# Edge rounds of a graph network: loaded rows in rings of four, segment numbers in 8 bits, and a written-out queue program

### What does this kernel compute?

```python
def _gcn_conv(x, W, b, src, dst, dinv):
    h = x @ W
    norm = dinv[src] * dinv[dst]
    agg = jax.ops.segment_sum(h[src] * norm[:, None], dst, num_segments=x.shape[0])
    agg = agg + (dinv * dinv)[:, None] * h
    return agg + b
x0 = x
x = _l2norm(_gcn_conv(x, W1, b1, src, dst, dinv))
def f(z):
    z1 = _l2norm(_gcn_conv(z, Wf1, bf1, src, dst, dinv))
    return _gcn_conv(z1, Wf2, bf2, src, dst, dinv) + z
k1 = f(x)
k2 = f(x + 0.5 * k1)
k3 = f(x + 0.5 * k2)
k4 = f(x + k3)
x = x + (k1 + 2.0 * k2 + 2.0 * k3 + k4) / 6.0
x = _gcn_conv(x, W2, b2, src, dst, dinv)
return _layernorm(x0 + x)
```

### What was edited?

`B1`, `B2`, `B3` and what lies in them (`RI`, `RO`, `YO`) get four buffers each. The queue program loads them four units ahead; the row constants `RW` keep two buffers, are loaded two units ahead, and are issued after `e_early` of unit u and before the other loads. The program of the queue is no longer a loop over pairs of units, but written out for each of the 50 units of each round. The segment numbers, in DRAM and in `seg_bc`, are uint8 in place of bf16. In round 7 the row of `M0` is written by ScalarE in place of GpSimd. Five semaphores of the dense part are no longer given back at its end.

```diff
--- before.py
+++ after.py
...
-    seg_dram = nc.dram_tensor("seg_dram", (ET, P), bf16).ap()
+    seg_dram = nc.dram_tensor("seg_dram", (ET, P), u8).ap()
...
-            seg_bf = sb("seg_bf", [ET, P], bf16, c)
+            seg_u8 = sb("seg_u8", [ET, P], u8, c)
...
-            seg_bc = sb("seg_bc", [P, ET * P], bf16, c)
+            seg_bc = sb("seg_bc", [P, ET * P], u8, c)
...
-            B1 = [sb(f"B1_{p}", [P, G, H], fp32, c) for p in range(2)]
-            B2 = [sb(f"B2_{p}", [P, G, H], fp32, c) for p in range(2)]
-            B3 = [sb(f"B3_{p}", [P, G, H], fp32, c) for p in range(2)]
+            B1 = [sb(f"B1_{r}", [P, G, H], fp32, c) for r in range(RING)]
+            B2 = [sb(f"B2_{r}", [P, G, H], fp32, c) for r in range(RING)]
+            B3 = [sb(f"B3_{r}", [P, G, H], fp32, c) for r in range(RING)]
...
-            RI = [B1[p][:, :, 0:D] for p in range(2)]
-            RO = [B2[p][:, :, 0:D] for p in range(2)]
+            RI = [B1[r][:, :, 0:D] for r in range(RING)]
+            RO = [B2[r][:, :, 0:D] for r in range(RING)]
...
-            YO = [B2[p][:, :, 0:D] for p in range(2)]
+            YO = [B2[r][:, :, 0:D] for r in range(RING)]
...
-            ri_out = [sem(f"ri_out{p}", c) for p in range(2)]
-            b1_in = [sem(f"b1_in{p}", c) for p in range(2)]
-            b2_in = [sem(f"b2_in{p}", c) for p in range(2)]
-            b3_in = [sem(f"b3_in{p}", c) for p in range(2)]
-            scat = [sem(f"scat{p}", c) for p in range(2)]
+            ri_out = [sem(f"ri_out{r}", c) for r in range(RING)]
+            b1_in = [sem(f"b1_in{r}", c) for r in range(RING)]
+            b2_in = [sem(f"b2_in{r}", c) for r in range(RING)]
+            b3_in = [sem(f"b3_in{r}", c) for r in range(RING)]
+            scat = [sem(f"scat{r}", c) for r in range(RING)]
...
-            POOL_ROW_L = [1, 3, 5, 7]
+            POOL_ROW_L = [1, 3, 5]
...
+            def of_ring(r):
+
+                return len(range(r, UNITS, RING))
+
+            def landed4(layers, s, u, r):
+
+                return (u - r) * (16 // RING) + 16 * (sum(1 for x_ in layers if x_ < s) * of_ring(r) + 1)
...
-                    def loads(u, p):
+                    def loads(u):
+                        r = u % RING
                         if s == 1:
-                            sp.dma_start(RI[p], slot_rows(resid_dram, u, 0)).then_inc(b1_in[p], 16)
+                            sp.dma_start(RI[r], slot_rows(resid_dram, u, 0)).then_inc(b1_in[r], 16)
                         elif s == ROUNDS - 1:
-                            sp.dma_start(RI[p], slot_rows(resid2_dram, u, 0)).then_inc(b1_in[p], 16)
+                            sp.dma_start(RI[r], slot_rows(resid2_dram, u, 0)).then_inc(b1_in[r], 16)
                         elif s in B1_L:
-                            sp.dma_start(B1[p][:, :, :], slot_rows(tables["w1"], u)).then_inc(b1_in[p], 16)
-                        if s in ROW_L:
-                            sp.dma_start(RW[p][0:9].bitcast(fp32), row_dram[bass.ds(u * G, G)].rearrange("g c j -> c g j")).then_inc(rw_in[p], 16)
+                            sp.dma_start(B1[r][:, :, :], slot_rows(tables["w1"], u)).then_inc(b1_in[r], 16)
                         if s in B2_L:
-                            sp.dma_start(B2[p][:, :, :], slot_rows(tables["w2"], u)).then_inc(b2_in[p], 16)
+                            sp.dma_start(B2[r][:, :, :], slot_rows(tables["w2"], u)).then_inc(b2_in[r], 16)
                         if s == 7:
-                            sp.dma_start(B3[p][:, :, :], slot_rows(tables["w3"], u)).then_inc(b3_in[p], 16)
-
-                    def stores(u, p):
+                            sp.dma_start(B3[r][:, :, :], slot_rows(tables["w3"], u)).then_inc(b3_in[r], 16)
+
+                    def row_loads(u):
+                        sp.dma_start(RW[u % 2][0:9].bitcast(fp32), row_dram[bass.ds(u * G, G)].rearrange("g c j -> c g j")
+                                     ).then_inc(rw_in[u % 2], 16)
+
+                    def stores(u):
                         if s < ROUNDS - 1:
                             first = SLOT_ROW0 + (E_PAD if s % 2 == 0 else 0)
                             of = ZT[:, bass.ds(u * G, G), 0:XW if s == 0 else H]
                             sp.wait_ge(ztil, u + (s * UNITS + 1))
-                            sp.dma_start(slot_rows(tables[STORED[s]], u, first), of).then_inc(zt_out[p], 16)
+                            sp.dma_start(slot_rows(tables[STORED[s]], u, first), of).then_inc(zt_out[u % 2], 16)
                         if s == 1:
                             sp.wait_ge(ri_done, u + 1)
-                            sp.dma_start(slot_rows(resid2_dram, u, 0), RO[p]).then_inc(ri_out[p], 16)
+                            sp.dma_start(slot_rows(resid2_dram, u, 0), RO[u % RING]).then_inc(ri_out[u % RING], 16)
 
                     def read(u):
 
@@ -1143,17 +1155,20 @@
                         elif s in B1_L:
                             sp.wait_ge(e_early, u + (PROD_L.index(s) * UNITS + 1))
 
-                    loads(0, 0)
-                    loads(1, 1)
-                    with sp.Fori(0, HALF - 1) as i:
-                        for p in range(2):
-                            read(i * 2 + p)
-                            loads(i * 2 + (p + 2), p)
-                            stores(i * 2 + p, p)
-                    if s == 2:
-                        row_table()
-                    for p in range(2):
-                        stores(UNITS - 2 + p, p)
+                    for u in range(RING):
+                        if s in ROW_L and u < 2:
+                            row_loads(u)
+                        loads(u)
+                    for u in range(UNITS):
+                        if s in ROW_L and u + 2 < UNITS:
+                            sp.wait_ge(e_early, u + (PROD_L.index(s) * UNITS + 1))
+                            row_loads(u + 2)
+                        if s in B1_L and u + RING < UNITS:
+                            read(u)
+                            loads(u + RING)
+                        if s == 2 and u == UNITS - 2:
+                            row_table()
+                        stores(u)
...
-                    def directions(u, p):
-                        wait_apart(pool, b1_in[p], landed(B1_L, s, u, p))
-                        wait_apart(pool, b2_in[p], landed(B2_L, s, u, p))
-                        nc.gpsimd.tensor_tensor(B2[p][:, :, :], B1[p][:, :, :], B2[p][:, :, :], ALU.add).then_inc(x_done, 1)
+                    def directions(u, r):
+                        wait_apart(pool, b1_in[r], landed4(B1_L, s, u, r))
+                        wait_apart(pool, b2_in[r], landed4(B2_L, s, u, r))
+                        nc.gpsimd.tensor_tensor(B2[r][:, :, :], B1[r][:, :, :], B2[r][:, :, :], ALU.add).then_inc(x_done, 1)
                         wait_apart(pool, x_done, u + 1)
-                        wait_apart(pool, b3_in[p], landed([7], s, u, p))
-                        nc.gpsimd.tensor_tensor(B2[p][:, :, :], B2[p][:, :, :], B3[p][:, :, :], ALU.add).then_inc(ws_added, 1)
-
-                    def scatter(u, p):
+                        wait_apart(pool, b3_in[r], landed4([7], s, u, r))
+                        nc.gpsimd.tensor_tensor(B2[r][:, :, :], B2[r][:, :, :], B3[r][:, :, :], ALU.add).then_inc(ws_added, 1)
+
+                    def scatter(u, r):
...
-                    def base_scale(u, p):
-                        wait_apart(act, b1_in[p], landed(B1_L, s, u, p))
+                    def base_scale(u, p, r):
+                        wait_apart(act, b1_in[r], landed4(B1_L, s, u, r))
                         wait_apart(act, e_early, u + (first - 1))
                         for g in range(G):
-                            ins = nc.scalar.activation(B4[p][:, g, :], B1[p][:, g, :], ACT.Copy,
+                            ins = nc.scalar.activation(B4[p][:, g, :], B1[r][:, g, :], ACT.Copy,
                                                        scale=c14[:, bass.ds(u * G + g, 1)])
...
-                    def residual(u, p):
+                    def residual(u, p, r):
                         dve.wait_ge(p_product, u + 1)
-                        dve.wait_ge(b1_in[p], landed(B1_L, s, u, p))
+                        dve.wait_ge(b1_in[r], landed4(B1_L, s, u, r))
                         dve.sem_inc(waited, 1)
-                        wait(dve, ri_out[p], (u - p) * 8)
+                        wait(dve, ri_out[r], (u - r) * (16 // RING))
...
-                        wait(dve, scat[p], (u - p) * 16)
-                        for g in range(G):
-                            ins = nc.vector.tensor_scalar(YO[p][:, g, :], Y2[p][:, g, :], emv[p][:, g, 0:1],
+                        wait(dve, scat[r], (u - r) * (32 // RING))
+                        for g in range(G):
+                            ins = nc.vector.tensor_scalar(YO[r][:, g, :], Y2[p][:, g, :], emv[p][:, g, 0:1],
```

More of the change, by code:

```diff
@@ L32, in bass_gnn_rk4_resnorm @@
     fp32r = mybir.dt.float32r
-    bf16 = mybir.dt.bfloat16
+    u8 = mybir.dt.uint8
```

(77 more changed lines are left out.)

### Where does the old version spend its time?

How to read it: one execution, slowest core, us unless ns; L and a number is a source line. 1 busy time by engine, 2 the same in 40 slices (tenths; PEclk the granted TensorE clock), 3 DMA queues, 4 the chain that set the end, 5 groups by cost and what they waited for, 6 DMA issues and landing times. The chain is left out here.

```text
span 5427.2 us, 110597 instructions
## 1 busy us (share of the span) xinstructions
PE 4295.5 (79%) x26759; PEld 3655.8 (67%) x26759; DVE 3470.3 (64%) x10623; ACT 2950.9 (54%) x10502; POOL 2904.9 (54%) x2842
## 2 busy tenths in 40 slices
PE   5888888888888888888884767678887776555876
PEld 4777777777788888888884556547646654554466
DVE  5666766777777777777773656537636544556466
ACT  3555555666666666666662754456666564333633
POOL 2767776555544444444442444356464446555677
PEclk8999999999999999999996976699999888887999
DMA  2444443222222222222233333355565555444633
GB/s 62 123 110 121 122 119 111 105 104 106 105 107 107 108 107 107 109 107 109 107 110 112 70 78 106 108 174 163 148 192 163 156 162 165 140 137 131 189 105 90
DMA packets 555584, 658.48 MB, mean 121 GB/s; under 512 B 66274, under 2 KB 417685, under 8 KB 555348
## 3 DMA queue, kind: packets, MB, share of 16 engines
q1 hardware_dynamic: 494356, 513.16, 27.9%
q0 software_dynamic: 61120, 144.14, 11.6%
HBM read 256.14 MB, written 401.74 MB: 121 GB/s over the span
## 5 line engine op out<-in xcount | busy, mean ns | idle before, releaser
L668 ACT ACTIVATE square<-U 128x256 f32<-128x256 f32 x1600 | 652.8, 410 | 508.8 <-DVE U L734 402.8
L830 POOL TENSOR_TENSOR WO<-U,S 128x512 f32<-128x512 f32 x400 | 415.6, 1042 | 912.1 <-DVE S L762 830.2
L1248 PE MATMUL AB<-CR,M 128*128 128x256 f32 (+1 forms) x2000 | 684.2, 427 | 192.1 <-ACT CR L1345 183.0
L717 DVE TENSOR_TENSOR LO<-TB,HI 128x512 fp32r<-128x512 f32 x800 | 552.2, 690 | 417.6 <-ACT HI L653 411.6
L1243 PE MATMUL AB<-GA,SM 128*128 128x256 f32 (+1 forms) x2000 | 650.5, 412 | 210.4 <-DMA GA<-table_w,src_row 61.2
L653 ACT CAST HI<-TB 128x512 fp32r<-128x512 f32 x800 | 461.6, 577 | 580.9 <-PE TB L133 580.6
L1179 POOL DMA_INDIRECT GA<-table_w,src_row x600 | 590.3, 984 | 316.3 <-issue 190.5
L1523 DVE TENSOR_TENSOR WB<-AB,ZT 128x512 f32<-128x512 f32 (+1 forms) x500 | 318.5, 637 | 622.3 <-ACT CR L1345 618.6
L126 PE MATMUL MB<-nw_hi,LO 128*128 128x256 f32 x2400 | 689.5, 287 | 0.0
L126 PE MATMUL MB<-nw_lo,HI 128*128 128x256 f32 x2400 | 688.6, 287 | 0.0
L126 PE MATMUL MB<-nw_hi,HI 128*128 128x256 f32 x2400 | 687.8, 287 | 0.0
(11 more groups left out here) (310 smaller groups left out, 12854.3 us busy)
## 6 DMA issues: line engine op xcount, KB each, us to landing
table_w<-WO SPq DMA_DIRECT2D x400, 256.0 KB, 2.0
table_w<-ZT SPq DMA_DIRECT2D x300, 256.0 KB
B<-table_w SPq DMA_DIRECT2D x300, 256.0 KB, 5.0
table_w<-WE SPq DMA_DIRECT2D x200, 256.0 KB, 2.0
table_ws<-WS SPq DMA_DIRECT2D x200, 256.0 KB, 2.0
table_x<-xt SPq DMA_DIRECT2D x200, 132.0 KB, 1.8
xt<-in_x_dram SPq DMA_DIRECT2D x200, 128.0 KB, 2.3
out_dram<-Y SPq DMA_DIRECT2D x200, 128.0 KB, 1.7
```

Of the source, the lines that this page charges most:

```text
L668: sq = nc.scalar.activation(square[l][:, g, :], of, ACT.Square, scale=SHRINK_OF[s], accum_out=norm2[l][:, g:g + 1])
L717: nc.vector.tensor_tensor(LO[l][:, :, :, :], turn(k)[:, :].rearrange("p (b g r) -> p b g r", b=KB, g=G), HI[l][:, :, :, :].bitcast(fp32), ...
L830: nc.gpsimd.tensor_tensor(to[:, :, :], of[:, :, :], S[l][:, :].unsqueeze(2).to_broadcast([P, G, H]), ALU.mult).then_inc(w_done[l], 1)
L1248: nc.tensor.matmul(AB[p][:, g, 0:w], M0[p][:, g, :], CR[1 - g][:, 0:w], start=False, stop=True).then_inc(summed, 1)
```

### How fast was the old version?

| | before |
|---|---|
| median of 3 runs | 5423.94 us (5422.45 to 5427.23) |
| profiled execution, its own time | 5429.06 us |
| its span | 5427.2 us |
| mean granted TensorE clock | 0.916 |
| busy share PE, PEld, DVE, ACT, POOL | 79%, 67%, 64%, 54%, 54% |
| moved by DMA | 658.48 MB, 121 GB/s |

### What was predicted before the run?

The prediction took the five row-loading edge rounds as what changes, round 7 worst, bound by a closed loop through the load's landing; -140 - 55 - 35 - 15 - 5 = -250 us, so 5174 us, range 5095 to 5265.

### Faster or slower?

The kernel now needs 6.1% less time.

The kernel after takes 5096.34 us (median of 4 runs, 5089.18 to 5103.9), against 5425.58 us (4 runs) for the kernel before: a ratio of 0.9391 with a 95% interval of 0.9373 to 0.9409, or 329 us less. Its profiled execution has a span of 5096.5 us, 330.7 us less than before, at a mean granted TensorE clock of 0.943.

The account below looks back on a forecast made before the run.

Parts of the forecast that it names:

- Round 7 is held by a closed loop through the landing of the load, and falls by 140 us, part being given back: Round 7: four units ahead cuts the landing out of the loop; 475 us falls to about 335, 6.5 to 7 a unit.
- Row constants queue behind larger bursts and give some back: Round 7: row constants, still two ahead, queue behind larger bursts, returning some of the gain; no separate size given.
- Round 5: minus 55: Round 5, 340 us: same load wait as round 7 without the late free; round 3, with less work, takes 235; minus 55.
- Round 1: minus 35, since TensorE at a granted clock of 0.63 holds it: Round 1: four buffers end VectorE's 86.7 us wait for its output store, but TensorE at clock 0.63 holds it; minus 35.
- The written-out queue program is worth nothing: Queue program written out per unit in place of the loop: put at nothing.
- Round 9: minus 15 by ending a wait of 49.8 us: Round 9: four buffers end VectorE's 49.8 us wait for the scatter; minus 15 us.
- Round 3: minus 5: Round 3, 235 us before: gives 5 us.
- the 8-bit numbers: nothing: Segment numbers as 8-bit: put at nothing.

### Why the prediction's time was right, and which of its steps missed

**The main cause.** The change made the kernel 329 us faster (5425.58 to 5096.34 us) mostly by taking the landing of loaded rows out of a loop that ScalarE's program order closed. With the loads alone put back to two units ahead, the kernel took 5295.84 us, 199.5 us more than the kernel after: 122 us more in round 7 and 78 us in round 5. In the kernel before, ScalarE waits 6.15 us in round 7, until 4709.53, for rows of unit u + 2 that it scales (line 1339). The timeline of round 7 shows what stands behind this:

```profile
4706.35 0.88 DVE L1587 SCALAR_TENSOR_TENSOR UB<-MB,dinv,B 128x256 f32<-128x256 f32 x2
...
4711.07 0.50 ACT L1371 ACTIVATE WB<-UB,shrunk 128x256 f32<-128x256 f32 x1
...
4712.66 0.16 DVE L1609 TENSOR_REDUCE kept<-pairs  x1 [0.41 <-ACT pairs L1376]
...
4713.77 0.88 DVE L1625 SCALAR_TENSOR_TENSOR ZT<-UB,eSD,B 128x256 f32 x2
...
4714.84 0.38 SPq L1119 DMA_DIRECT2D B<-table_w  x1
```

The squares of unit u + 1 (4711.07), whose sums give the norm of each row, need none of the awaited rows. Their input `UB` was written by 4707.23, but they come behind the scaling in ScalarE's program. The norm (4712.66) gives the result of unit u + 1 (4713.77), and that frees the buffers for the next load (4714.84), 9.22 us after the load of 4705.62. A copy of `CR` and a cast of `EH` stand behind the scaling too: VectorE waits 3.74 us, until 4710.96, for that copy, and reaches the norm only 0.41 us before the squares are ready. Which of the three held things back most was not separated. The Trainium skill, page "PSUM — Partial Sum Buffer", section "Engine vs sequencer instructions", states that the queues of ScalarE, VectorE and GpSimd are strictly first in, first out; the trace agrees for ScalarE, whose squares stay behind the 6.15 us wait.

In round 5 the same scaling holds back the result itself:

```profile
4211.88 0.17 DVE L1613 RECIPROCAL eSD<-kept 128x2 f32 x1 [0.18 <-DVE kept L1609]
...
4215.03 0.91 ACT L1339 ACTIVATE B<-B,c 128x256 f32<-128x256 f32 x2 [3.39 <-DMA B<-table_w]
...
4215.84 0.89 ACT L1361 ACTIVATE ZT<-UB,eSD 128x256 f32 x2
...
4217.03 0.40 SPq L1132 DMA_DIRECT2D table_w<-ZT  x1
...
4217.99 0.38 SPq L1119 DMA_DIRECT2D B<-table_w  x1
```

ScalarE could have written the result (line 1361) from 4212.05 on, when its factor `eSD` was there, but the scaling and its 3.39 us wait come first. The queue waits for that result, stores it (4217.03) and only then issues the next load (4217.99), although the buffers of that load had been read by 4214.65. So here the order of the queue's program closes the loop together with ScalarE's. To issue the load before that store was not tried.

The test of the reading is the kernel before with that scaling moved one position later and nothing else: 5265.04 us against 5422.28, 157 us less, round 7 from 482.4 to 407.9 us and round 5 from 342.2 to 262.8.

**Point by point.** The prediction was 5174 us in a range of 5095 to 5265, a gain of 250 us. The measured 5096.34 us lies 1.3 us inside the fast end of the range, and two of the four runs (5089.18 and 5094.54 us) lie outside it, so that the time fell in the range is partly luck. The gain was put 79 us too low: the terms of rounds 1, 5 and 7 were 85 us too small together, and only round 9's was too large, by 14.

- *Round 7 is held by a closed loop through the landing of the load, and falls by 140 us, part being given back.* Right that the landing stood in a closed loop, and close in size, but wrong in the path of the loop: 482.4 to 324.0 us, minus 158. The period is 6.13 us where 6.5 to 7 was forecast. The prediction had drawn the loop as running on through the base (the sum that the scaled rows go into) and the product's end to the next last read. That path leads to the result of unit u + 2. The loop that closes after a single unit runs through ScalarE's program order, as the run with the scaling moved shows.
- *Row constants queue behind larger bursts and give some back.* The first half came true, the sum of the step has the wrong sign. In round 7 the product that waits for them starts 4.4 us after their issue (median of 41 waits) where it was 2.8 us (44 waits). But their issue moved from behind the unit's result to behind `e_early` (VectorE has read the unit's product), and the prediction had no term for this. With them issued as before, the kernel after took 5167.43 us, 71 us more, 67 us of it in round 7. TensorE's wait for them there fell from 171.8 us (4565 to 4980 us of the kernel before) to 52.5 us.
- *Round 5: minus 55.* The term was sized too small: minus 91. The prediction said that the buffers of round 5 are not freed late; they are, as the queue stores the result before the next load (above). It also left a distance to round 3 for the greater work; round 5 now runs at 4.81 us a unit against 4.73 of round 3, so that the additional work costs 0.08 us a unit.
- *Round 1: minus 35, since TensorE at a granted clock of 0.63 holds it.* The step failed. The round fell by 66 us, and its granted clock rose from 0.64 to 0.81. With only VectorE's wait for the store of two units earlier put back (5137.73 us), 45 of the 66 us came back and the clock fell to 0.74. The larger part of what held the round was this wait, and TensorE was not the limit.
- *The written-out queue program is worth nothing.* The step failed. The kernel before with only that took 5367.49 us against 5422.28 (ratio 0.9903, 0.9882 to 0.9925): 55 us, of them 23 in round 1, 20 in round 5, 14 in round 7. The 23 us of round 1 agree with the 21 of its 66 us that the output buffers leave open. The Trainium skill, page "Runtime: NRT & Kernel Launch", section "Instruction fetch mechanics", states that run-time control flow is expensive and full unrolling preferred, and gives as one reason the instruction fetch after a taken branch whose target lies outside the window already fetched. The ratio agrees with the preference; whether fetch was the reason, no run here shows. In round 1 the loop's end adds 0.34 us once in two units, and the issues inside its body, where there is no such end, are slower too: 0.57 and 0.59 us apart, 0.42 and 0.51 written out. These 55 us were measured with two buffers, where the queue is inside the loops, and can't be added to what depth gives.
- *Round 9: minus 15 by ending a wait of 49.8 us.* Wrong: minus 1. The wait ended and the period stayed, 5.17 to 5.12 us a unit. GpSimd had no time to give, as its groups of gathers and scatters in round 9 of the kernel after show (busy us, mean ns, idle us before them):

```profile
L1194 POOL DMA_INDIRECT GA<-table_ws,src_row x95 | 93.6, 985 | 28.9 <-issue 20.1 <-DVE B L1651 8.8
L1214 POOL DMA_INDIRECT out_dram<-B,out_idx x90 | 90.4, 1004 | 28.9 <-issue 26.2 <-DVE B L1651 2.4 <-PE AB L1263 0.3
```

  93.6 + 28.9 + 90.4 + 28.9 = 241.8 us in a stretch of 241: gathers and scatters, four a unit at about 1.0 us and 0.3 us between them, fill it. The row on which the term of round 9 rested, GpSimd busy for 211.28 of 297 us (71%), hid the 0.3 us gaps.
- *Round 3: minus 5; the 8-bit numbers: nothing.* Both held. Round 3 gave 6.6 us. No run changed the 8-bit numbers alone, but rounds 2, 4, 6 and 8, which read the segment numbers and load no rows, stayed within 0.01 us a unit (2.59, 2.55, 2.55, 2.55 before; 2.58, 2.54, 2.54, 2.54 after).
- *The row of `M0`, moved to ScalarE in round 7*, had no term. Undone alone it costs 16 us (5111.8 us).

### What carries over to other kernels?

When an engine waits for a load, look at what stands behind the waiting instruction in that engine's program, and whether this leads to the event that frees the load's buffer: then the landing is paid once per unit, and either more depth or a later place for the instruction ends it. Here the later place alone gave 157 us for no memory. Look at the queue's own program too: a load that stands behind a store waits for that store's result. A queue program's own time is free only outside such loops; inside them the 0.35 to 0.58 us a unit of this kernel count, and when one loop is cut the next longer one (here over two units, through the row constants) sets the time. Before pricing an ended wait, add busy time and the gaps between back-to-back issues of the engine that paces the round.

### What was not expected of the hardware?

In round 1 TensorE's granted clock followed a wait of another engine: with nothing changed in the kernel after but VectorE's wait for an earlier store, it fell from 0.81 to 0.74. Round 1 of the kernel before, and two matmuls of the same form there, of the kernel before and of the kernel after:

```profile
3182.00:3479.00 297.00, 232.55 (x1068) 205.89 (x1068) 183.28 (x616) 129.91 (x469) 138.63 (x144) 0.64 0.38 102
```

```profile
3304.69 0.41 PE L126 MATMUL MB<-a1w_lo,EH 128*128 128x256 f32 x1
```

```profile
3304.53 0.28 PE L126 MATMUL MB<-a1w_lo,EH 128*128 128x256 f32 x1
```

The first window has TensorE busy 232.55 of 297 us at a granted clock of 0.64; after the change it is 176.73 of 236 us at 0.81. The matmul takes 0.41 us at the lower of the two levels (1.2 GHz; granted clock 0.50 from 3304.6 to 3305.2 us of the kernel before) and 0.28 us at the upper one (2.4 GHz; 1.00 from 3304.4 to 3304.9 us of the kernel after). A busy share of 78% meant slow matmuls with waits for VectorE between them, not an engine at its limit.
